# A selective scan on three engines: the product with B moved from VectorE to TensorE and GpSimd, the product with C shared with VectorE

## What was changed

Each state n has a kind, a letter of `KIND`. P: the product with B is a matmul by a diagonal of B (`pb`), from the transposed dt*x (`vt`, `ve`) and diagonals that ScalarE builds once a chunk (`db`, from B transposed, `bt` and `be`). G and R: GpSimd multiplies (`gb`). P and G: GpSimd multiplies with C, in place (`z`). R: the scan stays in PSUM and VectorE multiplies it with C (`c`). The scans write where an operand lay. dt*x (`v`) is made a pair ahead, by halves, from the tanh left in PSUM, and a factor of 0.0495 goes into the weights of B. The bank of the convolution is held until `xc`, that of dt until `v`. Stages outside the steps take other slots. Small constants move to make room (`s_da3` is loaded anew each chunk).

```diff
+NW, NBB, NCB = 5, 3, 4
+KIND = "GRPGPRPGPRPGPGRG"
+BPE = [n for n in range(NST) if KIND[n] in "PQ"]
+BPOOL = [n for n in range(NST) if KIND[n] in "GR"]
+CDVE = [n for n in range(NST) if KIND[n] in "QR"]
...
     if c > 0:
-        post_table(tl, c - 1, 6)
+        e = post_table(tl, c - 1, 7)
     if c + 1 < nch:
-        front_table(tl, c + 1, 52)
-        heavy_table(tl, c + 1, 142)
+        f = front_spread(tl, c + 1, e)
+        h = heavy_table(tl, c + 1, f)
...
-        yield ("u", c, p, n)
-        for jj in range(2):
-            yield ("s", c, p, n, jj)
...
+        if after:
+            if after[2] in BPE:
+                yield ("pb",) + after + (0,)
+            yield ("e",) + after + (0,)
+        if i + 2 < last and steps[i + 2][2] in BPOOL:
+            yield ("gb",) + steps[i + 2]
+        if i < last:
+            yield ("s", c, p, n, 0)
+        if before and before[2] in CDVE:
+            yield ("c",) + before + (0,)
...
+        if summed:
...
+            yield ("zs",) + summed
...
+        if before and before[2] not in CDVE:
+            yield ("z",) + before
...
-    "cv": lambda c, j: ("ci", c, j), "xd": lambda c, j: ("dl", c),
-    "dm": lambda c, p, jj: ("dh", c, p, jj), "zm": lambda c, p, h: ("g", c, p, h),
+    "cv": lambda c, j: ("xc", c, j), "xd": lambda c, j: ("dl", c),
+    "dm": lambda c, p, jj: ("v", c, p, jj), "vt": lambda c, p, jj: ("ve", c, p, jj), "bt": lambda c: ("be", c),
+    "zm": lambda c, p, h: ("g", c, p, h),
...
-    ps_v, ps_u, ps_y = psum("ps_v", 2 * TC), psum("ps_u", 2 * TC), psum("ps_y", 2 * TC)
+    ps_s, ps_y = psum("ps_s", 4 * TC), psum("ps_y", 2 * TC)
...
+    W = lambda s: pair(s_ring, s % NW)
+    WT = lambda s, jj: tile(s_ring, 2 * (s % NW) + jj)
+    SLOT = lambda s, jj: tile(ps_s, 2 * (s % 2) + jj)
...
+                    elif k == "pb":
+                        pe.wait_ge(*after("ve", c, p, jj))
+                        pe.wait_ge(*after("db", c, BPE.index(n), 1))
+                        if s >= 2:
+                            pe.wait_ge(*after(*emptied(s - 2, jj)))
+                        for tb in range(NB):
+                            last = pe.matmul(SLOT(s, jj)[:, 128 * tb:128 * (tb + 1)], s_vt[:, TC * jj + 128 * tb:TC * jj + 128 * (tb + 1)],
+                                             tile(s_db, BPE.index(n))[:, 128 * tb:128 * (tb + 1)], start=True, stop=True)
...
+                    elif k == "gb":
+                        pool.wait_ge(*after("v", c, p, 1))
+                        pool.wait_ge(*after("bB", c, p, n))
+                        if s >= NW:
+                            pool.wait_ge(*after("zs", *step(s - NW)))
+                        pool.tensor_tensor(W(s), pair(s_v[p % 2], 0), both(BB(bnum(c, p, n))), ALU.mult).then_inc(sem[k], 1)
                     elif k == "z":
...
-                        pool.tensor_tensor(Z(s), H(s), both(CB(s)), ALU.mult).then_inc(sem[k], 1)
+                        pool.tensor_tensor(W(s), W(s), both(CB(s)), ALU.mult).then_inc(sem[k], 1)
...
-                        v.tensor_mul(pair(ps_u, 0), pair(ps_v, 0), both(BB(s))).then_inc(sem[k], 1)
...
                         v.wait_ge(*after("e", c, p, n, jj))
+                        if n in BPE:
+                            v.wait_ge(*after("pb", c, p, n, jj))
+                            decay, u = WT(s, jj), SLOT(s, jj)
+                        else:
+                            v.wait_ge(*after("gb", c, p, n))
+                            decay, u = SLOT(s, jj), WT(s, jj)
+                        v.tensor_tensor_scan(SLOT(s, jj) if n in CDVE else WT(s, jj), decay, u, s_Hcar[:, a:a + 1] if c else 0.0,
                                              ALU.mult, ALU.add).then_inc(sem[k], 1)
+                    elif k == "c":
...
+                        v.tensor_mul(WT(s, jj), SLOT(s, jj), CB(s)).then_inc(sem[k], 1)
```

More of the change, by code:

```diff
@@ L64, in ffn_table, with norm_spread, ffn_spread @@
     return t + 9
+def norm_spread(tl, c, w, sq0, step):
+    for b in range(NB):
+        if w == "A":
+            put(tl, sq0 + step * b - 1, ("sm", c, w, b))
+        put(tl, sq0 + step * b, ("sq", c, w, b))
+    t = sq0 + step * (NB - 1)
+    if w != "A":
+        put(tl, t, ("l1", c, w))
+    put(tl, t, ("l2", c, w))
+    put(tl, t + 1, ("l3", c, w))
+    put(tl, t + 2, ("ln", c, w), ("rs", c, w))
+    put(tl, t + 3, ("l4", c, w))
+    for b in range(NB):
+        put(tl, t + 4 + 2 * b, ("app", c, w, b))
+        put(tl, t + 5 + 2 * b, ("tp", c, w, b))
+        put(tl, t + 6 + 2 * b, ("te", c, w, b))
+    return t + 13
+def ffn_spread(tl, c, w, t):
+    for b in range(NB):
+        for h in range(2):
+            g = t + 5 * (2 * b + h) // 2
+            put(tl, g, ("fm", c, w, b, h))
+            put(tl, g + 2, ("fr", c, w, b, h))
 def post_table(tl, c, t):
     for h in range(2):
-        t0 = t + 14 * h
         for b in range(NB):
-            put(tl, t0 + 2 * b, ("oa", c, h, b))
-            put(tl, t0 + 2 * b + 1, ("ob", c, h, b))
-            put(tl, t0 + 2 * b + 2, ("or", c, h, b))
+            g = t + 17 * h + 4 * b
+            put(tl, g, ("oa", c, h, b))
+            put(tl, g + 2, ("ob", c, h, b))
+            put(tl, g + 4, ("or", c, h, b))
         for e in range(2):
-            put(tl, t0 + 7 + e, ("lw", c, 2 + 2 * h + e))
-    e = ln_table(tl, c, "D", t + 17, 2, t + 23)
-    ffn_table(tl, c, "D", e)
+            put(tl, t + 17 * h + 13 + 2 * e, ("lw", c, 2 + 2 * h + e))
+    e = norm_spread(tl, c, "D", t + 22, 4)
+    ffn_spread(tl, c, "D", e)
     for b in range(NB):
-        put(tl, e + 2 * b + 3, ("yo", c, b))
+        put(tl, e + 5 * b + 5, ("yo", c, b))
+    return e + 7
 def front_table(tl, c, t):
@@ L100, in front_table, with front_spread @@
     return ln_table(tl, c, "C", e + 3, 2, e + 10)
+def front_spread(tl, c, t):
+    for b in range(NB):
+        put(tl, t + 5 * b, ("xi", c, b))
+    for i in range(3):
+        put(tl, t + i, ("dq", c, i))
+    e = norm_spread(tl, c, "A", t + 3, 5)
+    put(tl, e, ("xp", c))
+    put(tl, e + 1, ("xs", c))
+    put(tl, e + 2, ("hab", c))
+    t = e + 3
+    for b in range(NB):
+        for h in range(2):
+            put(tl, t + 4 * b + 2 * h, ("ya", c, b, h))
+            put(tl, t + 4 * b + 2 * h + 2, ("ra", c, b, h))
+    e = norm_spread(tl, c, "B", t + 5, 4)
+    ffn_spread(tl, c, "B", e)
+    for b in range(NB):
+        put(tl, e + 5 * b + 5, ("pk", c, b))
+    return norm_spread(tl, c, "C", e + 5, 5)
 def heavy_table(tl, c, t):
@@ L133, in chunk_table @@
     tl = {}
+    e = 58
     if c > 0:
-        post_table(tl, c - 1, 6)
+        e = post_table(tl, c - 1, 7)
     if c + 1 < nch:
-        front_table(tl, c + 1, 52)
-        heavy_table(tl, c + 1, 142)
+        f = front_spread(tl, c + 1, e)
+        h = heavy_table(tl, c + 1, f)
+        for k in range(len(BPE)):
+            for q in range(2):
+                put(tl, h + 2 * k + q, ("db", c + 1, k, q))
+    else:
+        f = e + 6
     for b in range(NB):
-        put(tl, (150 if c + 1 < nch else 62) + b, ("rl", c, b))
+        put(tl, f + 8 + b, ("rl", c, b))
     for e in range(2):
@@ L149, in pair_stages @@
     if nc_ < nch:
[L150 to L154, removed]
+        if (n, half) in ((10, 0), (11, 1)):
+            yield ("dm", nc_, np_, n // 11)
+        if (n, half) in ((10, 1), (12, 0)):
+            yield ("dh", nc_, np_, n // 12)
+            yield ("ds", nc_, np_, n // 12)
+        if (n, half) in ((11, 0), (12, 1)):
+            yield ("v", nc_, np_, n // 12)
+        if n in (9, 10) and half == 1:
+            yield ("wz", nc_, np_, n - 9)
+        if n == 14:
+            yield ("vt" if half == 0 else "ve", nc_, np_, 0)
+        if n == 15:
+            yield ("vt" if half == 0 else "ve", nc_, np_, 1)
         if n == 3 and half == 0:
@@ L157, in pair_stages @@
             yield ("dd", nc_, np_, 1)
[L158 to L165, removed]
+    if n in (5, 7) and half == 1:
+        yield ("zm", c, p, n // 7)
+    if n in (6, 8) and half == 0:
+        yield ("zt", c, p, n // 8)
+    if n in (6, 8) and half == 1:
+        yield ("g", c, p, n // 8)
 def order(nch):
@@ L172, in order @@
     front_table(tl, 0, 0)
-    heavy_table(tl, 0, 108)
+    h = heavy_table(tl, 0, 108)
+    for k in range(len(BPE)):
+        for q in range(2):
+            put(tl, h + k, ("db", 0, k, q))
     for slot in sorted(tl):
@@ L180, in order @@
         yield ("ds", 0, 0, jj)
-    for s in range(3):
-        yield ("bB",) + steps[s]
+        yield ("v", 0, 0, jj)
+        yield ("vt", 0, 0, jj)
+        yield ("ve", 0, 0, jj)
+    for s in range(4):
+        if steps[s][2] in BPOOL:
+            yield ("bB",) + steps[s]
+    for s in range(2):
         yield ("bC",) + steps[s]
     for jj in range(2):
+        if steps[0][2] in BPE:
+            yield ("pb",) + steps[0] + (jj,)
         yield ("e",) + steps[0] + (jj,)
[L186 to L194, removed]
-        yield ("u", c, p, n)
-        for jj in range(2):
-            yield ("s", c, p, n, jj)
```

(141 more changed lines are left out.)

177 lines of the change are left out of this document (108 added, 69 removed).

## The computation

```python
x = x + attn_a(layernorm(x))          # projection to 128, linear scan, projection back
x = x + ffn(layernorm(x), weight)     # 1024 x 1024 ternary weight
x = x + attn_b(layernorm(x))          # the selective scan below
x = x + ffn(layernorm(x), weight)

# attn_b: 2048 channels, 16 states each, 4096 time steps
xz = x @ W_in;  x_branch, z_branch = split(xz)
x_conv = silu(conv4(x_branch) + conv_b)
x_dbl = x_conv @ W_x                       # dt_low (64), B (16), C (16)
dt = sigmoid(dt_low @ W_dt + b_dt) * (0.1 - 0.001) + 0.001
def step(h, inp):
    dA = exp(dt_t[:, :, None] * A[None])
    h = dA * h + (dt_t * x_t)[:, :, None] * B_t[:, None, :]
    y_t = sum(h * C_t[:, None, :], axis=-1)
y = (ys + x_conv * D_param) * silu(z_branch)
return y @ W_out
```

## The kernel as it stood

| | before |
|---|---|
| time, median of 3 | 5060.49 us (5059.02 to 5060.85) |
| the profiled execution: time, span | 5053.95 us, 5052.4 us |
| VectorE (DVE) busy | 4323.4 us, 86% |
| TensorE (PE) busy, matmuls | 3108.7 us, 62% |
| ScalarE (ACT) busy | 2586.4 us, 51% |
| GpSimd (POOL) busy | 2559.4 us, 51% |
| chain that ended last | DVE 40%, issue 25%, PE 22%, POOL 4%, ACT 4%, DMA 3% |

### One profiled run, no edit

One profiled execution on the slowest core, in us unless ns is written; L12 is line 12 of the kernel. 1 busy time (PEld: TensorE's weight loads), 2 busy tenths in 40 slices (PEclk: granted clock), 3 DMA queues, 4 the chain that ended last, 5 costly groups with the idle time before them and its releaser, 6 DMA issues.

```text
span 5052.4 us, 74037 instructions; the slowest of 8 cores (5038.8 to 5052.4 us)
## 1 busy us (share of the span) xinstructions
PE 3108.7 (62%) x17666; PEld 2205.1 (44%) x17666; DVE 4323.4 (86%) x4213; ACT 2586.4 (51%) x4509; POOL 2559.4 (51%) x1297
## 2 busy tenths in 40 slices
PE   3255666656666566665657567566666656675556
PEld 1034444444444444444445444444444444444443
DVE  5068998889998898988998899988999889899994
ACT  3145653555546564456544665455644655443332
POOL 1235555545555455554555555554555545555552
PEclk8676887778877887777978788678887778786667
DMA  7734554535455354444545455554545545454442
GB/s 229 238 117 147 158 179 144 187 124 175 150 163 172 127 186 153 154 154 145 178 148 173 136 172 156 165 165 132 181 155 159 159 135 182 151 167 157 133 148 96
DMA packets 423060, 801.82 MB, mean 159 GB/s; under 512 B 47408, under 2 KB 85552, under 8 KB 415664
## 3 DMA queue, kind: packets, MB, share of 16 engines
q1 hardware_dynamic: 422640, 797.09, 50.2%
HBM read 745.01 MB, written 51.90 MB: 158 GB/s over the span
## 4 chain that ended last, share of the span: by engine, by line
DVE 40%; issue 25%; PE 22%; POOL 4%; ACT 4%; DMA 3%; DVEq 2%; SPq 0%; ACTq 0%; POOLq 0%
DVE s_ring L1014 18%; DVE ps_u L1002 16%; PE ps_y L683 5%; POOL s_ring L867 4%; PE ps_y L675 3%; DVE ps_v L993 2%; PE ps_b L623 2%; PE ps_a L623 2%; PE ps_a L661 2%; PE ps_b L661 2%; DMA s_ring<-Win 2%; PE ps_b L647 1%; DVE s_ygt L1026 1%; PE ps_a L614 1%; PE ps_b L614 1%
## 5 line engine op out<-in xcount | busy, mean ns | idle before, releaser
L867 POOL TENSOR_TENSOR s_ring<-s_ring 128x1024 f32<-128x1024 f32 x1024 | 2466.9, 2409 | 2199.1 <-DVE s_ring L1014 2066.9
L1014 DVE TENSOR_TENSOR_SCAN s_ring<-s_ring,s_Hcar,ps_u 128x512 f32<-128x512 f32 x1792 | 2216.9, 1269 | 226.8 <-DVE ps_u L1002 181.8
L683 PE MATMUL ps_y<-s_ident,s_ring 128*128 128x128 f32 x8192 | 1425.4, 331 | 1361.5 <-POOL s_ring L867 1361.0
L808 ACT ACTIVATE s_ring<-s_dt,s_Aneg 128x512 f32<-128x512 f32 x2048 | 1446.7, 719 | 936.5 <-DVE s_ring L1014 935.3
L683 PEld LDWEIGHTS ps_y<-s_ident,s_ring 128*128 128x128 f32 x8192 | 1183.8, 173 | 1642.1 <-issue 1617.7
L1002 DVE TENSOR_TENSOR ps_u<-ps_v,s_ring 128x1024 f32<-128x1024 f32 x1024 | 1259.7, 1230 | 83.4 <-DVE ps_v L993 11.6
L675 PE MATMUL ps_y<-s_dd,s_xc 128*128 128x128 f32 x1024 | 233.1, 420 | 260.1 <-DVE s_ygt L1026 256.8
L675 PEld LDWEIGHTS ps_y<-s_dd,s_xc 128*128 128x128 f32 x1024 | 217.2, 322 | 285.3 <-issue 285.3
L1014 DVE TENSOR_TENSOR_SCAN s_ring<-s_ring,ps_u 128x512 f32<-128x512 f32 x256 | 300.2, 1209 | 34.0 <-DVE ps_u L1002 26.5
L723 ACT ACTIVATE s_junk<-s_x 128x1024 bf16<-128x1024 f32 x128 | 134.7, 1053 | 189.9 <-DVE s_x L971 75.0
L813 ACT COPY s_Hcar<-s_ring 128x2 f32<-128x2 f32 x896 | 166.5, 186 | 109.1 <-DVE s_ring L1014 108.0
(11 more groups left out here) (151 smaller groups left out, 3141.4 us busy)
## 6 DMA issues: line engine op xcount, KB each, us to landing
s_ring<-bcr SPq DMA_DIRECT2D x2048, 256.0 KB, 3.6
s_w<-wlin_t SPq DMA_DIRECT2D x48, 1024.0 KB, 6.7
s_winx<-win_t SPq DMA_DIRECT2D x128, 256.0 KB, 4.1
s_winz<-win_t SPq DMA_DIRECT2D x128, 256.0 KB, 3.9
s_x<-x SPq DMA_DIRECT2D x32, 512.0 KB, 5.6
s_ring<-Win SPq DMA_DIRECT2D x8, 2048.0 KB, 16.7
park<-s_x SPq DMA_DIRECT2D x32, 512.0 KB, 4.5
s_dg<-cdiag SPq DMA_DIRECT2D x128, 128.0 KB, 3.9
```

The lines of the kernel that those rows point to most:

```text
L683: last = pe.matmul(yblock(tb, jj), Z(step_no(c, p, n))[:, jj, 128 * tb:128 * (tb + 1)], s_ident[:, :], is_transpose=True, start=False, sto ...
L808: act.activation(DA(s, jj), tile(s_dt[p % 2], jj), AF.Exp, scale=s_Aneg[:, a:a + 1]).then_inc(sem[k], 1)
L867: pool.tensor_tensor(Z(s), H(s), both(CB(s)), ALU.mult).then_inc(sem[k], 1)
L1014: v.tensor_tensor_scan(H(s)[:, jj, :], DA(s, jj), tile(ps_u, jj), s_Hcar[:, a:a + 1] if c else 0.0, ALU.mult, ALU.add).then_inc(sem[k], 1)
```

## Forecast, written ahead of the run

The limit was to move from VectorE at 4.1 us a step to TensorE at 3.7; with 0.4 of waits, 1024 x 4.1 = 4200 us plus 375 outside, less a little for slack, gave 4520 us, range 4230 to 4830.

## On the chip

Run time went down by 8.6%.

The kernel after takes 0.9138 of the time before (95% interval 0.9119 to 0.9156), some 4625 us against 5060. The median of its four timed runs, 4661.93 us, lies higher because two of them had one half of the chip at a lower TensorE clock; such runs are left out of all comparisons here. The profiled execution took 4616.66 us, with a span of 4615.1 us.

What follows compares the result with a forecast made beforehand.

Steps and rivals of the forecast that it cites:

- The step falls to 4.1 us.: The steps: from 4.57 us each to 4.1, TensorE's 3.7 plus 0.4 of waits, over 1024 steps.
- TensorE at 3.7 us a step: TensorE in the steps: 2.91 us plus 0.7 for 48 diagonal matmuls a pair, with dt*x transposes about 3.7.
- 0.4 us of waits a step: Steps: in-order engines sharing two longer-held banks still lose 0.4 us a step, as now; if waits nearly vanish, kernel 4250 us.
- VectorE at 3.2 and GpSimd at 3.3 us a step: Steps: VectorE falls from 4.11 to about 3.2 us; GpSimd, 22 products in 16 steps at 2.41 us, reaches 3.3.
- A little less for slack.: Whole kernel: five-deep ring and early products give slack, a little off 4200 plus 375 us, giving 4520.
- The way to slower: Diagonal matmuls cost full 426 ns, TensorE about 4.2 us, scans wait behind bursts: step 4.75, kernel about 5240 us; slower 0.09.

## Afterwards

### Why the prediction was right, and where its steps were not

The kernel was forecast at 4520 us, in 4230 to 4830; it took about 4625 us against 5060 before, the ratio 0.914. The direction, the cause and the order of size were right. Two terms of the sum were off, in opposite directions, so that the step came out right by luck, and one small term should not have been there.

**The main cause.** VectorE set the step before: in the middle of the run it was busy 899 us of 1000. The change took the 1.23 us product with B from it in each of the 1024 steps and gave back a product with C in four states of sixteen, so that VectorE's busy time fell from 4323 to 3424 us. What this relief is worth was read by undoing it: with both products divided as before, but all of the new ring, order and stage tables, and with dt*x in PSUM, the kernel took 4945 us, 320 more than the kernel after and 115 less than the kernel before. In that run making dt*x kept VectorE busy for 199 us, against 108 before and 88 after. Counting this difference in full, an estimate, the moved products gave between about 210 and 320 of the 435 us, about half to three quarters; the rest is the schedule and the shorter work on dt*x. The schedule cut VectorE's idle time in a step from 0.46 to 0.23 us.

**"The step falls to 4.1 us."** It fell from 4.57 to 4.12 us. Right, but by luck, as the sum of two errors that cancel:

- **TensorE at 3.7 us a step: mis-sized, it had 3.30.** The forecast took over TensorE's old work as it was, 2.91 us a step, and added 48 diagonal matmuls a pair (f32, 128x128) at 0.23 us each, 0.7 us a step. The pages show what became of both; first the transposes and the matmuls with the diagonal of D before, then the transposes, the new diagonal matmuls and those of D after:

```profile
L683 PE MATMUL ps_y<-s_ident,s_ring 128*128 128x128 f32 x8192 | 1425.4, 331 | 1361.5 <-POOL s_ring L867 1361.0
...
L675 PE MATMUL ps_y<-s_dd,s_xc 128*128 128x128 f32 x1024 | 233.1, 420 | 260.1 <-DVE s_ygt L1026 256.8
```

```profile
L863 PE MATMUL ps_y<-s_ident,s_ring 128*128 128x128 f32 x8192 | 1191.6, 294 | 365.3 <-POOL s_ring L1093 362.7
...
L838 PE MATMUL ps_s<-s_db,s_vt 128*128 128x128 f32 x6144 | 850.4, 291 | 30.9 <-DVE s_ring L1235 30.4
...
L826 PE MATMUL ps_y<-s_dd,s_xc 128*128 128x128 f32 x1024 | 154.4, 300 | 108.8 <-DVE s_zg L1256 108.8
```

  The new matmuls took 850 us, 0.83 us a step, a little more than forecast, and their price had two errors that nearly cancel. First, 0.23 us is the busy time of one row of the trace, but a matmul that is no transpose leaves two: the program issues 8 with the diagonal of D in each of 64 pairs, 512, and the trace has 1024 rows. So one had cost 0.46 us, not 0.23. Second, those rows had been read at the low clock. The windows view of the kernel before shows it, first the stretch ahead of such a group, then the group:

```profile
2048.00:2056.70 8.70, 2.54 (x11) 1.76 (x9) 7.94 (x8) 2.89 (x6) 5.46 (x2) 0.50 0.37 117
...
2056.70:2058.70 2.00, 1.91 (x9) 1.94 (x10) 1.90 (x3) 0.18 (x1) 0.06 (x1) 0.50 0.69 231
```

  TensorE was busy 2.5 us of 8.7, and the group ran at a granted clock of 0.50, that is 1.2 GHz and not 2.4. That there are just these two levels is also what the Trainium skill states in "TensorE: Matmul & The Clock Gate", section "What's actually happening". In the kernel after, a diagonal matmul took 0.28 us (850 us for 3072).

  What made TensorE cheaper than forecast was its old work. In the kernel after TensorE is busy 76% instead of 62%, and the granted clock of the middle is 0.91 instead of 0.79. The same 8192 transposes take 1192 us instead of 1425, the same matmuls with the diagonal of D 154 instead of 233: 312 us. With all else, the old work fell from 3109 to about 2550 us (3497 less 850 and some 93 for the transposes of dt*x), 0.5 us a step, more than half of what the new matmuls cost.

- **"0.4 us of waits a step": too small.** The busiest engine has 3.30 us and the step 4.12, so 0.8 us a step are waits. Cutting work on one engine at a time showed that none holds the step by itself any more: 342 us less on TensorE gave 144 us, 370 us less on VectorE 73 us, 412 us less on GpSimd 144 us. Three in-order engines, busy 77 to 80%, wait for one another. So of the 0.84 us that VectorE lost in a step, 0.39 came back as its idle time. The forecast had named this (three engines close together, waiting for one another in order) but sized it by the waits of a kernel that had one clear limit.

  Where VectorE waits is not where the forecast looked. Its longest waits in the middle 1000 us (total, times, longest), against that of the scans for the diagonal matmuls, are:

```profile
DVE s_v L1222 <- ACT s_dt L1000: 56.6, 26, 4.9
DVE s_zg L1256 <- PE ps_y L863: 37.0, 15, 6.9
...
DVE s_ring L1235 <- PE ps_s L838: 15.7, 17, 1.8
```

  The first is dt*x of the next pair, made behind ScalarE's last step for dt; the second is the gate at the end of a pair, behind the last transposes. Over the whole run the first is 245 us, where VectorE waited 17 us for the same in the kernel before. All 2048 scans of the kernel after together waited 172 us for other engines. GpSimd's longest wait, 661 us over the run, is for the transposes that free a place of the five in the ring. Whether another place for these stages or a deeper ring would shorten the kernel was not tried.

**VectorE at 3.2 and GpSimd at 3.3 us a step** were measured at 3.27 and 3.19. VectorE's product with C took 0.67 us per 512 columns, not 0.62, and GpSimd's products 2.36 us, not 2.41.

**"A little less for slack."** The forecast took some 50 us off its own sum of 4575 for the five-deep ring and the early products. The measured step of 4.12 us already has their help in it, and outside the steps nothing got shorter: the steps begin 21 us later than before. Without that term the forecast would have been 4575.

**The way to slower** that was named (diagonal matmuls at their full 0.43 us, the scans behind TensorE's bursts) did not come: one took 0.28 us, and in the middle 1000 us the scans waited 15.7 us for them. The bursts do cost. With the old tables put back in the kernel after, stages one or two slots apart, the kernel took 4758 and 4790 us, 133 and 165 us more, and the scans waited 30.7 us for the diagonal matmuls. What the new spacing is worth with the old division of the work was not measured by itself.

### What to carry to other kernels

When one engine is busy 90% of a stage, taking work from it pays only down to the next engines: here 0.84 us less gave 0.45 us, and with three in-order engines near 80%, a further microsecond taken from any one of them returned only 0.2 to 0.4. Price a new matmul by the busy time of one that the program issues and not of one row of the trace, and at the clock that it will run at: here the only rows to go by came behind a stretch with TensorE busy 2.5 us of 8.7, at half clock. And where the change fills an engine whose clock had been low, price its old work anew. When a product moves between VectorE and GpSimd, look where its operands lie: with one of them in PSUM, VectorE's product took 1.23 us, with both in SBUF 1.83, and GpSimd's grew from 2.36 to 2.69.

### What the runs showed of the hardware that was not expected

- A scan of 424 columns took 1.09 us and one of 512 1.27 us, so 17% less length gave 14% less time. If the time grows evenly with the length, an estimate from these two, about 0.2 us of a scan are fixed.
